# Two of sixteen scan states weighed on TensorE through diagonal matrices, and the clip of dt on ScalarE

**Trace summary.** The page is one execution under the profiler, slowest core; times in us unless marked ns, Lnnn a source line. Parts: engine busy times, 40 slices in busy tenths (PEclk is TensorE's granted clock), DMA queues, the critical chain, the costliest instruction groups (busy, mean ns, idle before and its releaser), DMA issues. The chain is left out here.

```text
span 8521.3 us, 107499 instructions
## 1 busy us (share of the span) xinstructions
PE 7199.0 (84%) x28624; PEld 4125.5 (48%) x28624; DVE 7468.1 (88%) x8300; ACT 4922.4 (58%) x11720; POOL 6869.8 (81%) x3058
## 2 busy tenths in 40 slices
PE   7568888888888888876888888888888887779999
PEld 3243554555555555544455545455554545434444
DVE  6922999999999999999999999999999999934443
ACT  3743666666666666666666666666666666610000
POOL 0613999999999999999999999999999999921110
PEclk9789999999999999977899999999999998889999
DMA  3273131323131323121223232323232322153442
GB/s 84 74 203 129 64 114 64 113 67 113 63 114 64 113 67 114 64 96 43 103 73 125 73 127 74 122 73 125 74 127 74 123 74 105 46 187 133 139 139 78
DMA packets 540787, 843.35 MB, mean 99 GB/s; under 512 B 112576, under 2 KB 260032, under 8 KB 522816
## 3 DMA queue, kind: packets, MB, share of 16 engines
q1 hardware_dynamic: 540224, 837.03, 29.6%
HBM read 583.83 MB, written 253.02 MB: 98 GB/s over the span
## 5 line engine op out<-in xcount | busy, mean ns | idle before, releaser
L1120 POOL TENSOR_TENSOR scan_w<-scan_du,scan_bcast_b 128x2048 f32<-128x2048 f32 x1023 | 4629.7, 4536 | 3.6 <-DMA scan_bcast_b<-bc 3.6
L1169 DVE TENSOR_TENSOR_SCAN scan_h<-scan_da,scan_state,scan_w 128x512 f32<-128x512 f32 x3072 | 3766.3, 1269 | 21.9 <-issue 14.5
L926 PE MATMUL scan_yT<-all_ident,scan_hc 128*128 128x128 f32 x12288 | 1991.5, 300 | 1010.1 <-DVE scan_hc L1179 994.7
L1026 ACT ACTIVATE scan_da<-scan_delta,scan_prm 128x512 f32<-128x512 f32 x4096 | 2802.9, 684 | 0.0
L926 PEld LDWEIGHTS scan_yT<-all_ident,scan_hc 128*128 128x128 f32 x12288 | 1464.0, 150 | 1975.6 <-DVE scan_hc L1179 1744.8
L1179 DVE TENSOR_TENSOR scan_hc<-scan_h,scan_bcast_c 128x512 f32<-128x512 f32 x3072 | 1935.4, 669 | 16.3 <-ACT scan_state L1006 16.3
L818 PE MATMUL scan_in_ps<-scan_hn,scan_win 128*128 128x512 f32 x3840 | 1737.1, 595 | 12.9 <-issue 12.9
L1006 ACT ACTIVATE scan_state<-scan_h 128x1 f32<-128x1 f32 x3072 | 518.2, 169 | 1756.7 <-DVE scan_h L1169 1755.1
L1129 POOL TENSOR_TENSOR scan_hp<-scan_hs,scan_bcast_c 128x512 f32<-128x512 f32 x1024 | 1306.3, 1276 | 71.9 <-issue 45.7
L1169 DVE TENSOR_TENSOR_SCAN scan_hs<-scan_da,scan_state,scan_w 128x512 f32<-128x512 f32 x1024 | 1283.9, 1254 | 27.8 <-ACT scan_da L1026 27.8
L818 PEld LDWEIGHTS scan_in_ps<-scan_hn,scan_win 128*128 128x128 f32 x3840 | 695.7, 191 | 719.3 <-issue 719.3
(11 more groups left out here) (126 smaller groups left out, 5517.9 us busy)
## 6 DMA issues: line engine op xcount, KB each, us to landing
yT<-scan_y_out SPq DMA_DIRECT2D x257, 256.0 KB, 2.0
scan_win<-winx SPq DMA_DIRECT2D x128, 512.0 KB, 3.5
xc<-scan_xc_out SPq DMA_DIRECT2D x256, 256.0 KB, 2.0
scan_xc<-xc SPq DMA_DIRECT2D x256, 256.0 KB, 3.5
scan_bcast_b<-bc SPq DMA_DIRECT2D x64, 1024.0 KB, 7.7
scan_bcast_c<-bc SPq DMA_DIRECT2D x64, 1024.0 KB, 8.1
scan_win<-winz SPq DMA_DIRECT2D x128, 512.0 KB, 4.7
scan_x<-x_pad SPq DMA_DIRECT2D x128, 257.5 KB, 2.6
```

The costliest lines, as they stand in the source:

```text
L926: last = nc.tensor.matmul(yT[:, tb], hc[:, i % NOUT, tb * P:(tb + 1) * P], ident[:], is_transpose=True, start=(i == 0 and tb == 0), stop=( ...
L1026: nc.scalar.activation(da[:, n % 2], delta[:, s], ACT.Exp, scale=decay(b, n)).then_inc(S["exp_done"], 1)
L1120: nc.gpsimd.tensor_tensor(w[:, g], du[:, s].unsqueeze(1).to_broadcast([P, G, T]), bcast_b[:, g * G:(g + 1) * G], ALU.mult).then_inc(S["w_d ...
L1169: nc.vector.tensor_tensor_scan(flip(b, h_slot(n)), flip(b, da[:, n % 2]), flip(b, w[:, n // G, n % G]), state_of(b, n), ALU.mult, ALU.add) ...
```

**Timings so far.**

- time, median of three runs: 8527.85 us (8518.41 to 8528.65)
- the profiled execution's own time: 8523.32 us
- its span: 8521.3 us
- TensorE matmul busy: 7199.0 us, 84%
- TensorE weight load busy: 4125.5 us, 48%
- VectorE busy: 7468.1 us, 88%
- ScalarE busy: 4922.4 us, 58%
- GpSimd busy: 6869.8 us, 81%
- mean granted TensorE clock: 0.921

**Computes.**

```python
D_STATE, D_INNER = 16, 2048          # L = 4096 tokens
def _direction(x_bdl, conv_w, conv_b, xproj_w, dtproj_w, dtproj_b, A_log, Dv):
    xc = depthwise_conv4(x_bdl, conv_w) + conv_b
    x_dbl = xc @ xproj_w.T                       # 64 + 16 + 16 columns
    dt = x_dbl[..., :64] @ dtproj_w.T + dtproj_b
    Bm, Cm = x_dbl[..., 64:80], x_dbl[..., 80:]
    xc = jnp.clip(xc, -10.0, 10.0)
    dt = jnp.clip(dt, 1e-05, 1.0)
    delta = jax.nn.softplus(dt + dtproj_b)
    A = -jnp.exp(A_log)
    # per token t and state n:
    #   h = exp(delta_t * A) * h + (delta_t * xc_t) * Bm[t, n]
    #   y_t = sum over n of h[n] * Cm[t, n]
    return y + xc * Dv
y = (direction(forward) + direction(backward)) * silu(z)
out = y @ out_proj_w.T
```

**Change tried.** Two of the twelve states that VectorE weighed, 4 and 10 (`TN`), are no longer weighed by it. TensorE transposes the scan's result unweighed into the PSUM bank of the input projection (`turn`), ScalarE copies it to SBUF (`turn_copy`), and TensorE multiplies it by a diagonal matrix of C for each 128 tokens and adds the product into `yT` (`add_turned`). GpSimd builds the diagonal matrices once per chunk, that is once in 16 passes (`make_diagonal`). The clip of `dt` moves from GpSimd to ScalarE as two Relu steps: the first replaces the plain read of PSUM, the second (`clip_step`) is one more activation, and the Exp that follows takes the new scale and bias. The slots of `hs` are now a ring of four shared by six states. The projection group is opened and closed by its first and last matmul in place of two matmuls by a zero tile, and the loop ahead of the scan is unrolled on TensorE.

```diff
@@ -27,14 +27,18 @@
 PN = [2, 5, 8, 11]
-VN = [n for n in range(NS) if n not in PN]
-NV, NP = len(VN), len(PN)
+TN = [4, 10]
+SN = sorted(PN + TN)
+VN = [n for n in range(NS) if n not in SN]
+NV, NP, NTN, NSN = len(VN), len(PN), len(TN), len(SN)
+NHS = 4
 NW = 4
...
 LOAD = 16
-NPAR = NS + 4
-BIAS, BIAS_HIGH, BIAS_LOW, ONE = range(NS, NPAR)
+NPAR = NS + 5
+RAISED, UPPER, BIAS_HIGH, BIAS_LOW1, ONE = range(NS, NPAR)
+DT_MIN, DT_MAX = 1e-5, 1.0
...
@@ -563,13 +566,14 @@
         state = sc.sb("state", [P, 2 * DB * NS])
-        v, dt = sc.sb("v", [P, T]), sc.sb("dt", [P, T])
+        v = sc.sb("v", [P, T])
         delta, u, du = (sc.sb(n, [P, 2, T]) for n in ("delta", "u", "du"))
...
-        hs, hp = sc.sb("hs", [P, NP, T]), sc.sb("hp", [P, NP, T])
+        hs, hp = sc.sb("hs", [P, NHS, T]), sc.sb("hp", [P, NP, T])
+        c_diag, h_turned = sc.sb("c_diag", [P, NTN, TB, P]), sc.sb("h_turned", [P, T])
         y_out = sc.sb("y_out", [P, 2, TB, P])
...
@@ -611,10 +616,17 @@
-        def h_slot(n):
-            if n in PN:
-                return hs[:, PN.index(n)]
-            return h[:, VN.index(n) % 2]
+        def h_slot(b, n):
+            if n in SN:
+                return hs[:, (b * NSN + SN.index(n)) % NHS]
+            return h[:, (b * NV + VN.index(n)) % 2]
+        def hc_slot(b, n):
+            return hc[:, (b * NV + VN.index(n)) % NOUT]
+        def in_copies(b):
+            return min(b + DB + 2, HALF) if back(b) else b + 1
@@ -640,6 +652,12 @@
         POOL_AT = [5, 8, 11, 14]
+        def turn_steps(b):
+            if b == 0:
+                return dict(mm=(6, 12), copy=(10, NS - 1), add=(12, NS - 1))
+            return dict(mm=(8, 12), copy=(12, NS - 1), add=(12, NS - 1))
         SKIP, DT_AT = 11, 13
@@ -826,16 +844,29 @@
-            def project(s):
-                nc.tensor.matmul(proj_ps[0:XO, :], wx[:, s], xc_out[:, s], start=False,
-                                 stop=False).then_inc(S["proj_mm"], 1)
-
-            def open_projection():
-                nc.tensor.matmul(proj_ps[0:XO, :], zero[:, 0:XO], zero[:], start=True, stop=False)
-
-            def close_projection():
-                nc.tensor.matmul(proj_ps[0:XO, :], zero[:, 0:XO], zero[:], start=False,
-                                 stop=True).then_inc(S["proj_closed"], 1)
+            def project(a):
+                nc.tensor.matmul(proj_ps[0:XO, :], wx[:, a % 2], xc_out[:, a % 2], start=(a % DB == 0),
+                                 stop=(a % DB == DB - 1)).then_inc(S["proj_mm"], 1)
+            def turn(b, k):
+                pe.wait_ge(S["scan_done"], b * NS + TN[k] + 1 + SCR)
+                pe.wait_ge(S["in_copied"], (in_copies(b) if b or k else DB + 1) + 2)
+                if b * NTN + k:
+                    pe.wait_ge(S["h_turn_copied"], b * NTN + k)
+                for tb in range(TB):
+                    last = nc.tensor.matmul(in_ps[:, tb * P:(tb + 1) * P], h_slot(b, TN[k])[:, tb * P:(tb + 1) * P],
+                                            ident[:], is_transpose=True, start=(tb == 0), stop=(tb == TB - 1))
+                last.then_inc(S["h_turn_mm"], 1)
+            def add_turned(b, k):
+                pe.wait_ge(S["h_turn_copied"], b * NTN + k + 1)
+                pe.wait_ge(S["c_diag_done"], b // DB * NTN + k + 1)
+                for tb in range(TB):
+                    last = nc.tensor.matmul(yT[:, tb], c_diag[:, k, tb], h_turned[:, tb * P:(tb + 1) * P],
+                                            start=False, stop=False)
+                last.then_inc(S["h_turned_used"], 1)
...
@@ -876,12 +909,9 @@
                     pe.wait_ge(S["proj_copied"], a // DB)
-                    open_projection()
                 pe.wait_ge(S["xc_copied"], a + 3)
                 pe.wait_ge(a_in[a % 2], (a // 2 + 1) * (NA * LOAD))
-                project(a % 2)
-                if a % DB == DB - 1:
-                    close_projection()
+                project(a)
@@ -906,12 +936,18 @@
                         if n in when["into"]:
-                            in_step(i, when["into"].index(n))
+                            in_step(i, when["into"].index(n), b)
                     for a, when in ins:
...
                             project_step(a)
+                    turns = turn_steps(b)
+                    for k in range(NTN):
+                        if n == turns["add"][k] and n > turns["mm"][k]:
+                            add_turned(b, k)
+                        if n == turns["mm"][k]:
+                            turn(b, k)
                     if n == SKIP:
...
@@ -946,12 +980,19 @@
                 act.wait_ge(S["dt_mm"], b + 1)
-                nc.scalar.activation(dt[:], dt_ps[:], ACT.Identity, bias=decay(b, BIAS)).then_inc(S["dt_read"], 1)
+                nc.scalar.activation(v[:], dt_ps[:], ACT.Relu, bias=decay(b, RAISED)).then_inc(S["dt_read"], 1)
+            def clip_step(b):
+                act.wait_ge(S["dt_read"], b + 1)
+                nc.scalar.activation(v[:], v[:], ACT.Relu, bias=decay(b, UPPER), scale=-1.0
+                                     ).then_inc(S["v_done"], 1)
...
                 act.wait_ge(S["v_done"], b + 1)
-                nc.scalar.activation(v[:], v[:], ACT.Exp, bias=decay(b, BIAS_LOW)).then_inc(S["mag_done"], 1)
+                nc.scalar.activation(v[:], v[:], ACT.Exp, bias=decay(b, BIAS_LOW1), scale=-1.0
+                                     ).then_inc(S["mag_done"], 1)
...
@@ -991,6 +1032,13 @@
+            def turn_copy(b, k):
+                act.wait_ge(S["h_turn_mm"], b * NTN + k + 1)
+                if b * NTN + k:
+                    act.wait_ge(S["h_turned_used"], b * NTN + k)
+                nc.scalar.activation(h_turned[:], in_ps[:], ACT.Copy).then_inc(S["h_turn_copied"], 1)
             def diagonal(s, db):
...
@@ -1036,7 +1084,9 @@
                         dt_read(b + 1)
-                    if nxt and n == (5 if late else 4):
+                    if nxt and n == (5 if late else 2):
+                        clip_step(b + 1)
+                    if nxt and n == (6 if late else 4):
                         exp_step(b + 1)
@@ -1060,27 +1110,31 @@
                             xc_copy(a % 2, block_of(a))
+                    for k in range(NTN):
+                        if n == turn_steps(b)["copy"][k]:
+                            turn_copy(b, k)
@@ -1091,10 +1145,15 @@
         def _(pool):
-            def clip_v(b):
-
-                hold(pool, S["dt_read"], b + 1, S["passed"])
-                nc.gpsimd.tensor_scalar(v[:], dt[:], 1.0, 1e-5, ALU.min, ALU.max).then_inc(S["v_done"], 1)
+            def make_diagonal(b, k):
+                n = TN[k]
+                pool.wait_ge(c_loaded[n // G], (b // DB + 1) * LOAD)
+                if b:
+                    pool.wait_ge(S["h_turned_used"], (b - 1) * NTN + k + 1)
+                nc.gpsimd.tensor_tensor(c_diag[:, k], bcast_c[:, n].rearrange("p (b t) -> p b t", t=P),
+                                        ident[:].unsqueeze(1).to_broadcast([P, TB, P]), ALU.mult
+                                        ).then_inc(S["c_diag_done"], 1)
@@ -1126,19 +1185,20 @@
                 pool.wait_ge(S["hp_used"], b * NP + i + 1)
-                nc.gpsimd.tensor_tensor(hp[:, i], hs[:, i], bcast_c[:, n], ALU.mult).then_inc(S["hp_done"], 1)
+                nc.gpsimd.tensor_tensor(hp[:, i], h_slot(b, n), bcast_c[:, n], ALU.mult).then_inc(S["hp_done"], 1)
...
                 weigh_b(b, 2)
-                if nxt:
-                    clip_v(b + 1)
                 weigh_c(b, 0)
...
                 weigh_c(b, 2)
+                if b % DB == 0:
+                    for k in range(NTN):
+                        make_diagonal(b, k)
                 if nxt:
@@ -1146,9 +1206,7 @@
             pool.sem_inc(S["hp_done"], NP)
-            nc.gpsimd.memset(zero[:], 0.0).then_inc(S["setup"], 1)
             nc.gpsimd.memset(state[:], 0.0).then_inc(S["setup"], 1)
-            clip_v(0)
             scan_input(0)
@@ -1162,11 +1220,15 @@
                     dve.wait_ge(S["w_done"], b * NS + (n + 1 if n < G else n + G))
-                if n in PN:
-                    dve.wait_ge(S["hp_done"], b * NP + PN.index(n) + 1)
+                if n in SN:
+                    g = b * NSN + SN.index(n) - NHS
+                    if g >= 0 and SN[g % NSN] in PN:
+                        dve.wait_ge(S["hp_done"], g // NSN * NP + PN.index(SN[g % NSN]) + 1 + NP)
+                    elif g >= 0:
+                        dve.wait_ge(S["h_turn_mm"], g // NSN * NTN + TN.index(SN[g % NSN]) + 1)
                 else:
                     dve.wait_ge(S["hc_done"], b * NV + VN.index(n) + 1)
-                nc.vector.tensor_tensor_scan(flip(b, h_slot(n)), flip(b, da[:, n % 2]), flip(b, w[:, n // G, n % G]),
+                nc.vector.tensor_tensor_scan(flip(b, h_slot(b, n)), flip(b, da[:, n % 2]), flip(b, w[:, n // G, n % G]),
                                              state_of(b, n), ALU.mult, ALU.add).then_inc(S["scan_done"], 1)
```

(56 more changed lines are left out.)

**Estimate beforehand.** GpSimd, near 25.05 us a pass against VectorE's 24.6, was to set the pace; 0.65 to 0.7 us gained times 256 passes gives 165 to 180 us, less 15 to 20 us for late copies: 8370 us, range 8315 to 8445.

**Outcome.** The edit saved 2.3% of the run time.

| | before | after |
|---|---|---|
| time, median | 8528.25 us | 8328.57 us (8326.7 to 8330.34, 4 runs) |
| ratio | | 0.9768, 95% interval 0.9752 to 0.9785 |
| span of the profiled execution | 8521.3 us | 8325.9 us |
| mean granted TensorE clock | 0.921 | 0.948 |

The change made the kernel 200 us faster. The whole gain lies in the 256 passes: by the start times of their first and last scans, with a scan's length added, they took 6706 us before (772.4 to 7478.5 us) and 6505 us after (775.6 to 7280.4 us), 26.20 and 25.41 us a pass. The scan stage of the kernel before thus ran from 772 to 7479 us of its span, and not from about 1,070 to 7,700.

What follows compares the result with a forecast made beforehand.

Steps and rivals of the forecast that it cites:

- VectorE was full before: In the scan passes, VectorE's sixteen scans and twelve weighings make about 25.8 us against a 25.7 us pass: no slack.
- the 1.18 us taken from it: Two weighings fewer on VectorE in each scan pass, 1.18 us less, bringing it to 24.6 us.
- two weighings cost one scan: On VectorE in a scan pass, two weighings take as long as one scan, 1.18 us.
- GpSimd would set the new pace: In the scan passes, GpSimd loses 0.70 us, gains 0.16 us of diagonals, and limits the pass near 25.05 us.
- VectorE's other half microsecond: The part of VectorE's 1.18 us saving per pass beyond the 0.65 to 0.7 us gained; said to buy nothing.
- the term of the pass length: A scan pass before the change takes 25.7 us, from 133 decays in 214 us, sixteen a pass.
- that of the clip: Taking the clip of dt off GpSimd saves 0.70 us a pass, from its start to the next instruction's.
- 15 to 20 us off for copies that TensorE makes late: Copies that ScalarE takes from TensorE come later in the passes; 15 to 20 us deducted from the gain.
- TensorE would hold: In the scan passes, TensorE goes from 21.6 to 24 us busy, with 2.5 us for eight added matmuls, and copes.
- ScalarE had room: In each scan pass ScalarE gains a clip and two copies, about 2 us, on 1882.60 of 2800 us busy.
- The way to slower: TensorE's queue fills, a scan pass takes 26.0 us and the end comes at 8600 us; chance of slower 0.06.

**Why the prediction was right, and where its size was off.**

**The main cause.** A pass took 25.98 us on VectorE and 25.80 us on GpSimd, so each was within 0.2 us of the other. The change shortens both: VectorE by two weighings to 24.78 us, GpSimd by the clip, less the diagonals, to 25.11 us. Each half alone gave next to nothing: the clip moved alone 8529.09 us against 8527.93 us before (ratio 1.0002, 0.9992 to 1.0011), and all the rest of the change, with the clip left on GpSimd, 8499.85 against 8530.95 us, 31 us. Together they gave 200 us. This shows that the gain comes from lowering two nearly equal limits at once.

**That VectorE was full before and that the 1.18 us taken from it would not all be gained: right.** It takes 1.20 us less, and a pass became 0.79 us shorter (26.20 to 25.41 us over all 256).

**That two weighings cost one scan, read from start to start: right.** The record of a weighing lasts 0.67 us and of a scan 1.27, but neighbours overlap, and the starts lie 0.59 and 1.18 us apart. The Trainium skill, "Perfetto Trace Analysis", section "GPSIMD Engine Instruction", gives the same advice for GpSimd: time by the spacing of starts, since reported spans are unreliable. The trace agrees: the record of the clip on GpSimd lasts 0.61 us, and the next instruction starts 0.70 us after it.

**That GpSimd would set the new pace: half right.** Its pass, 24.95 us and 0.16 us for the diagonals, was foreseen as 25.05 us and lies at 25.11. But it is not alone. With GpSimd relieved of another 0.7 us a pass the kernel took 8323.73 us, 5 us less; with TensorE relieved of the eight products it took 8310.54, 18 us less, which is not firm; with both, 8258.74, 70 us less. So after the change GpSimd's 25.11 us stands beside a second limit of 25.1 to 25.2 us: VectorE's 24.78 us and its waits for TensorE and ScalarE. The prediction said that VectorE's other half microsecond buys nothing. It did not shorten the pass; VectorE's new waits fell into it, and the 8.6 us that VectorE now stands idle in 800 us are 0.27 us a pass of it.

**The size: the term of the pass length was too small, and so was that of the clip.** The forecast was 0.65 to 0.7 us a pass, 8370 us in all; measured were 0.79 us a pass and 8328.57 us, inside the range of 8315 to 8445. The pass was read as 25.7 us, from 133 decays in 214 us, where one instruction more or less at the edge of so short a window is 0.2 us a pass; from one scan to the same scan a pass later it is 25.98 us. The prediction held the better number in its hand: sixteen scans of 1.18 us and twelve weighings of 0.59 us make 25.96 us, and not the 25.8 that it put down. By 25.96 the same reasoning gives 0.91 us a pass, where it gave 0.65. The clip was read as 0.70 us, start to next start, while it also pushed its own start 0.12 us away from the instruction ahead: GpSimd's pass shrank by 0.85 us, from 25.80 us. That the new pace still came out at 25.05, near the measured 25.11, is in part luck: a clip read too cheap stood against a pass read too short.

From 25.98 to 25.11 us would be 0.87 us, 223 us in all, and 201 came. About 14 of the 22 missing are in the last sixteen passes of the first direction, which took 27.2 us each before and after: another limit, on which the change had no hold. In them ScalarE waits for TensorE's convolution, 30.8 us before and 34.2 us after. The prediction took 15 to 20 us off for copies that TensorE makes late; the size fits, but the greater part of what was missing came from those sixteen passes, which it did not foresee.

**That TensorE would hold: right, with a margin read too small.** It was put at 24 us a pass. Its busy time per pass went from 692.53/30.9 = 22.4 us to 722.89/31.8 = 22.7 us, although the products' records make 2.3 us a pass (2.5 foreseen). The granted clock, a mean over times at 1.2 and at 2.4 GHz, rose from 0.94 to 0.97 in the same stretch, and the old transposes got shorter with it, 294 to 276 ns a record. The projection of B, C and dt, which lost its two matmuls by a zero tile for each chunk, fell from 51.9 to 41.3 us in the 800. The rest of the difference is not traced; records that overlap may be part of it. The Trainium skill, "TensorE: Matmul & The Clock Gate", Part 1, says that activity is what releases the half-rate clock. By that rule a TensorE that waits less should run faster, and the trace agrees: its waits for VectorE fell from 105.6 us to 76.6 us in the 800 us.

**ScalarE had room: right.** It went from 544.88 to 613.61 of 800 us busy. What it lost is order, not time: it stands 40.7 us in 800 waiting for the transposes that it copies. That reaches VectorE: its wait for ScalarE's small copies of the states, from 1060 to 7250 us, was 33.6 us with the clip of xc left out and 0.3 us with the products left out as well.

**The way to slower** was a queue of TensorE that fills until a pass takes 26.0 us. It did not come; and since a pass took 26.0 us before the change, that would have been no slower than before.

**What stays open.** VectorE's wait for the transposes, through the ring's slot, is 10.7 us outside the sixteen passes of 27.2 us and 29.0 us in them; more slots in the ring were not tried, nor was anything on those sixteen passes. VectorE's idle time, 0.27 us a pass from 2600 to 3400 us, is only a part of the 0.4 us between its own 24.78 us and the pass of 25.2 us; the rest was not traced. A delay that only uses up the overlap of two neighbouring records leaves no gap in the trace.

**What to carry to other kernels.**

When the passes of two engines lie within 1% of each other (here 25.98 and 25.80 us), price a change by both: moving work off one of them alone gave 0 and 31 us, and off both 200 us. Count the period of a loop from one instruction to the same one a pass later, over several passes, and not by counting in a short window; look too for stretches with a period of their own, which the change may not reach (here 16 passes of 27.2 us, before and after); and price an instruction by how much the whole period shrinks, since it also delays its own start. When relieving an engine that looks full gives nothing, relieve the next one together with it before giving it up (here 5 and 18 us alone, 70 us together).

**What the hardware showed that I had not expected.**

On GpSimd a 128x512 fp32 tensor_scalar with min and max took 0.61 us (613 ns mean of 256), and the same instruction in the same place, in place on the same tile, with min and add took 1.93 us (1925 ns mean of 256). The second form made the kernel 8762.42 us, 2.8% slower than before the change, against 8499.85 us with the first. Which property of the pair of operations, or of its constants, makes the difference was not tried.
